# Splitting of two weight matrices redistributed over GpSimd, ScalarE and VectorE in the first round of a macaron layer

**Trace summary.** One profiled execution on the slowest core, in us unless ns is written; L12 is line 12 of the kernel. 1 busy time (PEld: TensorE's weight loads), 2 busy tenths in 40 slices (PEclk: granted clock), 3 DMA queues, 4 the chain that ended last, 5 costly groups with the idle time before them and its releaser, 6 DMA issues.

```text
span 1146.6 us, 22049 instructions; the slowest of 8 cores (1138.6 to 1146.6 us)
## 1 busy us (share of the span) xinstructions
PE 1078.6 (94%) x8499; PEld 698.8 (61%) x8572; DVE 662.0 (58%) x1082; ACT 322.4 (28%) x568; POOL 191.1 (17%) x334
## 2 busy tenths in 40 slices
PE   4778989999999999999899999999999999999997
PEld 3335555668668667757757847847858744444443
DVE  6866656635555555465464474474431467666667
ACT  4721313122432442442441441441441420000000
POOL 0698888810000000000000000000000000000000
PEclk9988989999999999999999999999999999999999
DMA  8614333312212312212222122041036323444442
GB/s 265 169 58 127 111 128 112 129 38 74 57 37 75 57 38 75 38 56 75 33 52 69 25 75 65 23 81 47 2 74 195 101 65 101 129 131 127 144 131 92
DMA packets 89334, 99.79 MB, mean 87 GB/s; under 512 B 66192, under 2 KB 66192, under 8 KB 89232
## 3 DMA queue, kind: packets, MB, share of 16 engines
q1 hardware_dynamic: 67824, 78.46, 24.5%
q0 software_dynamic: 4224, 14.68, 4.0%
q10 hardware_dynamic: 17184, 5.25, 2.4%
HBM read 53.81 MB, written 29.36 MB: 73 GB/s over the span
## 4 chain that ended last, share of the span: by engine, by line
PE 84%; DVE 6%; DMA 3%; issue 2%; DVEq 2%; ACT 2%; POOL 1%; ACTq 0%; SPq 0%; POOLq 0%
PE PS L372 18%; PE PS L419 17%; PE PS L435 15%; PE PS L554 14%; PE PS L345 6%; PE PS L575 4%; DMA UTH<-BC 2%; PE PS L403 2%; PE PS L484 1%; PE PS L503 1%; PE PS L524 1%; PE PS L535 1%; PE PS L448 1%; DVE BC L858 1%; PE PS L511 1%
## 5 line engine op out<-in xcount | busy, mean ns | idle before, releaser
L372 PE MATMUL PS<-WV,UTH 128*128 128x512 bf16 x682 | 162.3, 387 | 16.7 <-DMA UTH<-BC 10.4
L554 PE MATMUL PS<-WV,WQ 128*128 128x512 bf16 x752 | 167.1, 379 | 1.1 <-issue 0.3
L554 PEld LDWEIGHTS PS<-WV,WQ 128*128 128x128 bf16 x768 | 74.9, 98 | 90.7 <-issue 0.7
L435 PE MATMUL PS<-UTH,WG 128*128 128x256 bf16 x1024 | 129.2, 273 | 0.0
L372 PEld LDWEIGHTS PS<-WV,UTH 128*128 128x128 bf16 x704 | 67.0, 99 | 99.6 <-issue 28.6
L1406 POOL TENSOR_SCALAR HBD<-HS,PAR 128x256 f32<-128x256 f32 x32 | 17.9, 572 | 652.8 <-PE PS L511 534.4
L435 PEld LDWEIGHTS PS<-UTH,WG 128*128 128x128 bf16 x1024 | 97.5, 98 | 18.7 <-issue 5.9
L419 PE MATMUL PS<-UTH,WK 128*128 128x256 bf16 x704 | 88.5, 274 | 0.0
L372 PE MATMUL PS<-WV,UTL 128*128 128x512 bf16 x339 | 84.7, 387 | 0.7
L345 PE MATMUL PS<-WF,UQT 128*128 128x512 bf16 x305 | 72.0, 388 | 9.8 <-ACT VS L1106 5.2
L419 PEld LDWEIGHTS PS<-UTH,WK 128*128 128x128 bf16 x704 | 69.4, 99 | 12.3 <-issue 0.6
(11 more groups left out here) (199 smaller groups left out, 1624.7 us busy)
## 6 DMA issues: line engine op xcount, KB each, us to landing
XS<-x SPq DMA_DIRECT2D x20, 512.0 KB, 4.3
x2s<-XS SPq DMA_DIRECT2D x16, 512.0 KB, 3.3
os<-OFS SPq DMA_DIRECT2D x16, 512.0 KB, 2.9
WQ<-os SPq DMA_DIRECT2D x16, 512.0 KB, 6.0
WK<-x2s SPq DMA_DIRECT2D x16, 512.0 KB, 4.8
y<-WK SPq DMA_DIRECT2D x15, 512.0 KB, 2.6
WG<-wf SPq DMA_DIRECT2D x8, 512.0 KB, 14.6
WQ<-wv SPq DMA_DIRECT2D x4, 512.0 KB, 18.6
```

The costliest lines, as they stand in the source:

```text
L372: ins = e.matmul(ps, x[:, dt * 256 + il * 128:dt * 256 + (il + 1) * 128], WV[:, c:c + 512], start=(n == 0), stop=(n == 23))
L435: ins = e.matmul(ps[:, m * 256:(m + 1) * 256], WG[:, c:c + 128], x[:, dt * 256:(dt + 1) * 256], start=(n == 0), stop=(n == 23))
L554: ins = e.matmul(ps, OT[t % 4][:, b:b + 128], WV[:, c:c + 512], start=(n == 0), stop=(n == 23))
```

**Starting point.**

| what | us |
|---|---|
| three runs | 1143.89, 1228.94, 1283.97 |
| the profiled execution, its time | 1148.13 |
| its span, slowest core | 1146.6 |
| spans of the 8 cores | 1138.6 to 1146.6 |
| PE busy | 1078.6 (94%) |
| DVE busy | 662.0 (58%) |
| ACT busy | 322.4 (28%) |
| POOL busy | 191.1 (17%) |

**Task.**

```
x = x + 0.5 * ffn(layernorm(x), wf)       # rows and wf rounded to int8 steps, 1024 x 1024
x = x + attention(layernorm(x))           # gated linear attention, 16 heads:
                                          # q, k = u@Wq, u@Wk (512 columns), v, g = u@Wv, u@Wg (1024)
                                          # decay from u@Wgk1@Wgk2, scan over rows, norm, gate, @Wo
x = x + 0.5 * ffn(layernorm(x), wf)
```

**Patch.**

- GpSimd puts a drain (wait until its own earlier instructions have ended) between its pieces of 256 columns, for the low parts of Wv and Wk only.
- GpSimd makes the low parts of Wv's chunks 0 to 5; VectorE makes those of chunks 6 and 7, whole, between its work on the first two tiles, whose order is moved to fit.
- The high parts of Wk are cast by ScalarE, not by GpSimd.
- TensorE does both halves of the first V tile together: high by high for both, then low u by high Wv for both, then the second tile's transpose, then high u by low Wv.
- ScalarE's order changes in the prefix: in round 0 the scales of the next round come before V's third eviction, and in rounds 1 and 2 V's fourth eviction comes before the next variance (`act_istd2`).

```diff
+    def pe_v_first(e):
+
+        ps = [unit(e, "v", 0, 0, h) for h in range(2)]
+        e.wait_ge(*at("a_uh", 0, 0))
+        for k, (x, lo) in enumerate(((UTH, 0), (UTL, 0), (UTH, 1))):
+            if k == 1:
+                e.wait_ge(*at("v_ul", 0, 0))
+            for h in range(2):
+                for dt in range(8):
+                    if h == 0 and k != 1:
+                        e.wait_ge(*at(("g_wvl" if dt < 6 else "v_wvl") if lo else "a_wvh", dt))
+                    c = lo * 8 * D + dt * D + h * 512
+                    ins = e.matmul(ps[h], x[:, dt * 256:dt * 256 + 128], WV[:, c:c + 512],
+                                   start=(k + dt == 0), stop=(k == 2 and dt == 7))
+                if k == 2:
+                    done(ins, "t_v", 0, 0, h)
+            if k == 1:
+                pe_u(e, 0, 1)
...
         for r in range(NP):
-            pe_v(e, r, 0, 0)
             if r == 0:
-                pe_u(e, 0, 1)
-                pe_v(e, r, 0, 1)
+                pe_v_first(e)
                 pe_z(e, r)
                 pe_v(e, r, 1, 0)
...
+    def dve_wvl(e, c):
+        e.wait_ge(*at("a_wvh", c))
+        done(e.tensor_tensor(WV[:, (8 + c) * D:(9 + c) * D], WVS[c], WV[:, c * D:(c + 1) * D], ALU.subtract),
+             "v_wvl", c)
...
         dve_apply(e, 0, 0)
         dve_u(e, 0, 0)
-        dve_apply(e, 0, 1)
+        dve_f1(e, 0, 1)
         dve_ul(e, 0, 0)
+        dve_x2(e, 0, 1)
+        dve_wvl(e, 6)
         dve_u(e, 0, 1)
+        dve_wvl(e, 7)
         dve_ul(e, 0, 1)
...
+    def act_wkh(e, c):
+        e.wait_ge(d_wk[c // 4], 16 * 4)
+        done(e.copy(WK[:, c * KD:(c + 1) * KD], WKS[c]), "a_wkh", c)
...
         act_istd2(e, 0, 0)
         act_uh(e, 0, 0)
+        for c in range(6):
+            act_wkh(e, c)
         act_istd2(e, 0, 1)
         for r in range(NP):
-            act_v(e, r, 0, 0)
             if r == 0:
                 act_uh(e, 0, 1)
+                for c in range(6, 8):
+                    act_wkh(e, c)
+                act_v(e, r, 0, 0)
                 act_v(e, r, 0, 1)
                 act_z(e, r)
+                act_istd(e, r + 1)
                 act_v(e, r, 1, 0)
-                act_istd(e, r + 1)
                 act_log(e, r)
                 act_uq(e, r + 1, 0)
                 act_v(e, r, 1, 1)
             else:
+                act_v(e, r, 0, 0)
                 act_z(e, r)
...
             act_decay(e, r)
-            act_istd2(e, r + 1, 0)
             if r > 0:
                 act_v(e, r, 1, 1)
+            act_istd2(e, r + 1, 0)
             act_istd2(e, r + 1, 1)
...
+    def apart(e, n):
+
+        for i in range(0, n, 256):
+            if i > 0:
+                e.drain()
+            yield slice(i, i + 256)
...
-        for c in range(8):
+        for c in range(6):
             e.wait_ge(*at("a_wvh", c))
             hi, lo = WV[:, c * D:(c + 1) * D], WV[:, (8 + c) * D:(9 + c) * D]
-            for p in pieces(D):
+            if c > 0:
+                e.drain()
+            for p in apart(e, D):
                 ins = e.tensor_tensor(lo[:, p], WVS[c][:, p], hi[:, p], ALU.subtract)
             done(ins, "g_wvl", c)
         for c in range(8):
-            e.wait_ge(d_wk[c // 4], 16 * 4)
-            for p in pieces(KD):
-                ins = e.tensor_copy(WK[:, c * KD:(c + 1) * KD][:, p], WKS[c][:, p])
-            done(ins, "g_wkh", c)
-        for c in range(8):
-            e.wait_ge(*at("g_wkh", c))
+            e.wait_ge(*at("a_wkh", c))
             hi, lo = WK[:, c * KD:(c + 1) * KD], WK[:, (8 + c) * KD:(9 + c) * KD]
-            for p in pieces(KD):
+            if c > 0:
+                e.drain()
+            for p in apart(e, KD):
                 ins = e.tensor_tensor(lo[:, p], WKS[c][:, p], hi[:, p], ALU.subtract)
             done(ins, "g_wk", c)
```

More of the change, by code:

```diff
@@ L178, in build_program @@
     A_ROUND = (0, 1, 2, 4, 6)
-    for nm in ("a_wvh", "g_wvl", "g_wkh", "g_wk", "v_wfm"):
+    for nm in ("a_wvh", "a_wkh", "g_wk", "v_wfm"):
         signal(nm, chunks8)
+    signal("g_wvl", chunks8[:6])
+    signal("v_wvl", chunks8[6:])
     signal("t_wft", chunks8)
@@ L368, in pe_v @@
             for dt in range(8):
-                if (r, il, h) == (0, 0, 0) and n < 16:
-                    e.wait_ge(*at("g_wvl" if lo else "a_wvh", dt))
                 c = lo * 8 * D + dt * D + h * 512
@@ L596, in tensor_body @@
             else:
+                pe_v(e, r, 0, 0)
                 pe_z(e, r)
@@ L1352, in gpsimd_body @@
         e.wait_ge(*at("g_wk", 7))
+        e.wait_ge(*at("v_wvl", 7))
         e.wait_ge(*at("v_wfr", 7))
```

**Forecast.** The prediction took TensorE, busy 94% of the span, to set the end, but to be starved at the start, where the change acts. About 10 us up to T and 2 to 3 in rounds 1 and 2: 1143.9 less 12, 1132 us, range 1123 to 1143.

**Effect.** The kernel now needs 1.2% less time.

Undisturbed runs of the changed kernel took 1127.84, 1130.64 and 1132.51 us, those of the kernel before 1143.89 and 1144.72 us. The ratio is 0.9878, with a 95% interval of 0.9828 to 0.9927: some 14 us less. (Executions in which one die ran at a lower clock, such as 1229.68 us after and 1283.97 us before, are left out of every comparison here.)

The account below looks back on a forecast made before the run.

Parts of the forecast that it names:

- TensorE's restart: After the wait for T: predicted to come near 78 instead of 87.8, 10 us gained.
- The warning that the waits overlap: Up to T: the 10 us gained is not the sum of all TensorE waits, since they overlap.
- The reason given for the first V tile: First V rows: two chunks on VectorE and low-part work of x done first remove TensorE's waits, about 5 us.
- the step behind it: Chain to T: drains give VectorE an opening and Wk's casts leave GpSimd, taking 5 us off.
- the six counted: ScalarE: six more casts, about 0.6 us each, were said to lie where it idles.
- Drains "give VectorE an opening": Wk's low parts on GpSimd: drains let in VectorE's subtraction of the mean, 6.32 us against its twin's 0.75.
- "Drains cost a tenth": Wv's low parts: GpSimd was to finish near 57 even if drains cost a tenth.
- Rounds 1 and 2: ScalarE empties V before the next variance: 2 to 3 of 5.2 us of TensorE waits saved, VectorE's chain partly taking over.
- The way to the other side: Second half's variance delayed, VectorE still stalling on GpSimd, drains stretching Wk's low parts: nothing gained, 1148 us.

**Why the prediction was right about the time and wrong about two of its steps.**

**The main cause.** The gain comes from two things that act together: TensorE does everything of the first V tile that needs no low part of Wv first, and VectorE's subtraction of the mean is not held behind GpSimd's run of subtractions for Wk's low parts. Put into the old kernel alone, TensorE's order (with ScalarE's cast of the second tile's u moved ahead, which it needs) took 1144.1 to 1147.5 us, a ratio of 0.9998, and drains between GpSimd's pieces took 1138.9 to 1141.7 us, 0.9956. Both together took 1129.4 to 1130.9 us, 0.9862, the whole gain of the change (0.9878). The separate effects add up to 0.5%, the pair brings 1.4%. With the order alone the subtraction began over four microseconds earlier, lasted 11.03 us instead of 6.3, and still ended 0.55 us after GpSimd's last piece. With the drains alone it took 0.9 us, but VectorE came to it late, since the second tile's u stood in TensorE's queue behind Wv's last low part. Each edit removes one of two waits in a row, and the other wait takes back most or all of what it saves.

**The time.** 1143.9 less 12 us, 1132 us, was forecast; undisturbed runs took 1127.8 to 1132.5, some 14 us less than before. Up to T the forecast was right in size and place: TensorE's restart there was to come 10 us earlier, near 78 us instead of 87.8. On the slowest core of the profile it came at 79.7; in the median of the cores it came at 77.1 instead of 88.1, and from the first cast of u to that point 10.6 us went (6.4 in the V tile, 4.2 behind it). VectorE was to reach the subtraction about 4.6 us earlier; counted from the first cast of u it came 4.7 us earlier (18.0 to 13.3, medians). The warning that the waits overlap was right too. Behind T the total came right partly by luck, as told under rounds 1 and 2.

**The reason given for the first V tile and the step behind it.** The prediction let two chunks of Wv on VectorE take away TensorE's waits for low parts, beside the new order, and let Wk's casts leaving GpSimd open VectorE's way, beside the drains. What it credited to the moved work failed. With all eight chunks and the casts left on GpSimd, and only order and drains changed, the time was 1129.4 to 1130.9 us: no less gain than with the moved work. With the moved work and TensorE's old order it was 1133.8 to 1135.0 us, TensorE still waited 4.5 us for low parts, and the V tile took 19.6 us (19.0 before). VectorE, too, reached the subtraction 13.3 to 13.4 us after the first u in every version with the new order, and 18.0 to 21.5 us after it in every version with the old. The order makes late low parts cheap: with order and drains alone GpSimd ended them at 66.1 us, in the old kernel at 61.9, and TensorE waited 1.43 us, where it had waited 3.4. Beside the order the moved work is a second way to the same end: with both and without drains the kernel took 1130.5 to 1132.4 us, and the subtraction 1.1 us. Whether the chunks of Wv or the casts of Wk do it there was not tested. (The change moves eight casts of Wk to ScalarE, not the six counted; they took 4.5 us there.)

**Drains "give VectorE an opening".** This is shown by the old kernel with drains alone, where the subtraction met the same pieces of Wk and fell from 6.3 to 0.9 us. With order and drains together it met GpSimd's casts, which have no drains, so there the drains also acted by putting GpSimd's work off. In the changed kernel they are not needed: I had expected VectorE to wait 4 to 5 us in the kernel without drains, and it did not. "Drains cost a tenth" was too little: the last two low parts of Wv on GpSimd took 3.37 and 4.04 us against 2.99 in the old kernel (11.95 for four), and GpSimd ended its six at 59.7 us, not near 57 (medians of the cores: 58.6, and 56.0 without drains). It cost nothing, since TensorE asks for them after 65 us.

**VectorE and GpSimd block each other** in the traces, in both directions: a subtraction took 11.03 us instead of 0.75 on VectorE, and eight pieces 8.46 instead of 5.06 on GpSimd. The Trainium skill, "SBUF — State Buffer", section "Who interferes with whom", says that VectorE in its two-port modes and GpSimd contend for a shared port pair, an exclusive lock, and that whichever issues first holds it for its whole instruction while the other is blocked. Which mode the subtraction ran in, no row here names; that they block each other agrees. That the wait would end with that one instruction does not: VectorE was held for sixteen pieces of 0.63 us in a row. The measurement decides.

**Rounds 1 and 2.** Two to three microseconds of the sum were counted there for ScalarE's new order. This step failed: with the old order put back the kernel took 1129.4 to 1132.5 us, as without. TensorE's wait for the eviction came back (4.9 us), but in the changed kernel 0.7 us of it are left and a wait of 3.3 us for VectorE's R stands in its place, 4.0 us in all. The prediction saw that VectorE's chain would take over "partly"; it does so nearly in full. The two stretches behind T did become 4.8 us shorter, by something the prediction had no term for, so that the sum came out near the measured time in part by luck. From T to the next round's Wgk1 product, the two kernels in which TensorE idles 4.8 us or more before T need 38.0 and 38.4 us at a granted clock of 0.91, the six in which it idles 1.5 us or less need 33.1 to 36.7 us at 0.93 to 1.00 (medians of the cores). So a long stall before T goes with a longer stretch behind it, and part of that is clock; that the stall itself brings it is argued, since no run changed the stall alone. What shortens the last stretch before the first output round by 2.6 us stays open: all versions with the moved work have it (113.4 to 115.5 us), the four without it do not (117.7 to 118.2 us), and ScalarE's order there is not the reason. In that stretch TensorE idles 4.3 to 5.3 us in the former and 6.1 to 6.6 us in the latter, and the granted clock is 0.99 to 1.00 against 0.97 to 0.98.

**The way to the other side** (added subtractions on VectorE and casts on ScalarE delay the second tile's variance, VectorE still stalls, nothing is gained) did not come: the first V tile took 12.6 us and the wait for T was 0.6 us.

**What to carry to other kernels.**

Where one engine's wait leads into another's, edits that remove one each can show little or nothing alone and everything together; so test the pair before either is dropped. Ahead of a late operand, put all work that does not need it, and in another engine's queue put nothing that others wait for behind that operand: this order did more here than sharing out the work that made the operand late. When a short VectorE instruction shows a duration many times that of its twin, look for a run of GpSimd instructions that ends where it ends.

**What the runs showed of the hardware that was not expected.**

- A VectorE instruction of 0.75 us was held for 11.03 us by a run of sixteen GpSimd subtractions that left no gap, and ended 0.55 us after the last. Where it met pieces with drains between them it took 0.75 to 1.25 us.
- Not every run on GpSimd does this. In the old kernel a scaling with two operations took 1.34 us in the middle of Wv's sixteen subtractions; a run of casts let the subtraction through in 1.00 us and needed 3.26 us itself instead of 2.81; and without drains, but with Wk's casts on ScalarE, a scaling came through in 0.98 us, and the subtraction, on five of the 8 cores, in 1.08 to 1.10 us in the middle of eight pieces. What decides which engine gets in was not settled.
- A drain between pieces is not free: two pieces of Wk with drains take 1.48 us plus 0.16 us of gap, 1.64, where two without took 1.26 (5.06 for eight): 0.19 us for each drain.
- Behind a long wait of TensorE the granted clock was lower. With the order alone, the window of the 10.62 us wait was granted 0.63 of the full clock, and the later one from 102 us, with 8.09 us busy of 12, 0.86 (us, then PE, PEld, DVE, ACT and POOL busy, PEclk, DMA share, GB/s):

```profile
78.00:90.00 12.00, 2.45 (x12) 1.44 (x13) 9.21 (x17) 4.99 (x9) 8.94 (x15) 0.63 0.38 109
90.00:102.00 12.00, 12.00 (x84) 7.86 (x83) 6.82 (x11) 2.17 (x3) 9.72 (x19) 0.95 0.35 90
102.00:114.00 12.00, 8.09 (x45) 5.41 (x44) 8.51 (x12) 0.89 (x4) 9.87 (x19) 0.86 0.59 188
```

The same windows with order and drains together, where the wait before T was 1.1 us, are at the upper level (2.4 GHz) throughout:

```profile
78.00:90.00 12.00, 10.66 (x76) 6.37 (x74) 7.73 (x13) 4.28 (x5) 9.77 (x14) 1.00 0.07 23
90.00:102.00 12.00, 10.25 (x80) 7.57 (x78) 8.77 (x14) 1.78 (x6) 9.27 (x14) 1.00 0.55 154
102.00:114.00 12.00, 11.28 (x141) 7.02 (x139) 8.92 (x12) 4.14 (x7) 9.36 (x18) 1.00 0.47 133
```
